# Context values spread over the feed-forward layer, rows turned in fp32, and three orders of work moved

### What is the reference?

```python
# stage 1: unit-length rows of every head, correlation, fitness, softmax, causal
g = (layernorm(x) @ Wg.T + bg)                      # 16 heads of 8
corr = g . g / (|g_i| |g_j| + 1e-8)                 # then mask, (corr + 1) / 2
fitness = 1 / ((mean_j corr + 0.5) * sum_i 1 / (mean_j corr + 0.5))
x = x + softmax(masked(corr * fitness)) @ v @ Wo.T + bo
# stage 2
x = x + cross_attention(layernorm(x), ctx)          # rotary, 16 heads
# stage 3: one scale for all of x, one for all of h
def act_fake_quant(x, clip):
    scale = sigmoid(clip) * max(abs(x)) / 127
    return clip(round(x / scale), -128, 127) * scale
xq = act_fake_quant(layernorm(x), clip_x)
h = act_fake_quant(silu(xq @ q(w_gate).T) * (xq @ q(w_up).T), clip_down)
x = x + h @ q(w_down).T                             # 352 hidden values
# stages 4 to 6
x = x + causal_attention(layernorm(x))
x = x + latent_attention(ctx, layernorm(x), mask)   # k, v from layernorm(ctx) @ Wkv, 8 heads of 64
x = x + fp6_linear(layernorm(x), weight, bias)
```

### What does the change do?

Prologue: the loads are issued in another order; batches 8 to 15 are normalised on ScalarE and not on VectorE; the row lengths and unit rows are made first for batches 0 to 3 and then for the rest, the second logarithm and exponential standing at slot -5 of the first attention; of the four blocks of unit rows the last two are made in slots -1 and 1; the clearing of `vz` and `gz` goes from GpSimd to ScalarE; `unread` goes from 37 matmuls to 14; the quantising of the down weights goes to slot -2.

Feed-forward: the normalised rows are turned in fp32 (`turned_rows`, into the free quarter of `big`) before the scale is known, and quantised after it, so that the bf16 transposes and their copies between quantising and the gate and up matmuls are gone; the clearing of the last part of `hT` goes from GpSimd to ScalarE; the context's value rows are made 1 to 4 ahead of the maximum of x in one bank (before: in two), 5 to 8 one in each block, 9 to 11 behind the blocks (before: 10 and 11).

Causal attention: ScalarE's copy of the second turned row stands behind the head masks in slot -3; the fifth quantised block of h stands in slot -1 (before: in slot 0 or earlier); the four parts of the fp6 quantising of the last weights go from slots -2 to 4 to slots 16 to 22.

```diff
--- before.py
+++ after.py
         silu = [flat_l[:, i * 512:(i + 1) * 512] for i in range(CH)]
-        xq32 = flat_l[:, 1536:2048].rearrange("p (k d) -> p k d", k=4)
-        xqb = [flat_l[:, 2048 + i * 256:2304 + i * 256].bitcast(bf16).rearrange("p (k d) -> p k d", k=4) for i in range(2)]
-        xqT = flat_l[:, 2560:2816].bitcast(bf16)
+        xT32 = [big[:, CH, 512 * g:512 * (g + 1)] for g in range(G)]
+        xq32 = flat_l[:, 1536:2048]
+        xqT = [flat_l[:, i:i + 256].bitcast(bf16) for i in (2048, 2304, 2560, 3200)]
...
                 if j == 0:
                     sp.dma_start(ident[:, :], ident_in).then_inc(s_("in_a"), 16)
+                elif j == 1:
                     sp.dma_start(sqa_sb[:, :, :], sq_a).then_inc(s_("in_a"), 16)
                     sp.dma_start(col_sb[:, :], cols).then_inc(s_("in_a"), 16)
+                    sp.dma_start(head_sb[:, :], head_in).then_inc(s_("in_a"), 16)
                     sp.dma_start(rowa_sb[:, :, :], rows_a).then_inc(s_("in_a"), 16)
-            sp.dma_start(head_sb[:, :], head_in).then_inc(s_("in_a"), 16)
...
             def prologue():
                 pe.wait_ge(s_("in_a"), IN_A)
-                for j in range(5):
-                    if j < 4:
-                        pe_until.wait_ge("p_xn", j + 1)
-                        pe_until.wait_ge("p_xnT", j - 1)
-                        for k in range(4):
-                            last = transpose(M[j % 2][:, k * T:(k + 1) * T], xn_all[:, 4 * j + k, :], ident[:, :])
-                        last.then_inc(s_("p_T"), 1)
-                    if j > 0:
-                        pe_until.wait_ge("p_xnT", j)
-                        for k in range(4):
-                            last = put((halfA + halfB)[j - 1][:, k * D:(k + 1) * D], xnT[:, 4 * j - 4 + k, :], SQ["a0_g"])
-                        last.then_inc(s_("p_g"), 1)
+
+                def turned(j):
+                    pe_until.wait_ge("p_xn", min(j + 1, 2))
+                    pe_until.wait_ge("p_xa", j - 1)
+                    pe_until.wait_ge("p_xnT", j - 1)
+                    for k in range(4):
+                        last = transpose(M[j % 2][:, k * T:(k + 1) * T], xn_all[:, 4 * j + k, :], ident[:, :])
+                    last.then_inc(s_("p_T"), 1)
+
+                def projected(j):
+                    pe_until.wait_ge("p_xnT", j + 1)
+                    for k in range(4):
+                        last = put((halfA + halfB)[j][:, k * D:(k + 1) * D], xnT[:, 4 * j + k, :], SQ["a0_g"])
+                    last.then_inc(s_("p_g"), 1)
+
+                turned(0)
+                projected(0)
+                turned(1)
+                turned(2)
+                projected(1)
+                turned(3)
+                projected(2)
+                projected(3)
                 pe_until.wait_ge("p_bv", 1)
                 put(OB[:, 0:D], bvcol[:, :], SQ["a0_o"]).then_inc(s_("p_bo"), 1)
-                pe.wait_ge(s_("in_b"), IN_B)
-                unread(16)
-                pe_until.wait_ge("p_nn", 1)
-                unread(9)
...
                     if -8 < u < -3:
-                        unread(3)
+                        unread((6, 0, 0, 8)[u + 7])
...
-                pe_until.wait_ge("v_out", n if n >= 12 else n - 1 if n < 5 else n)
+                pe_until.wait_ge("v_out", n if n > 1 else 0)
                 put(bank, ctx[:, n, :], lwkv[:, INNER:]).then_inc(s_("v_v"), 1)
...
             def hidden_layer():
-                for n in range(1, 5):
-                    ctx_value(n, M[n % 2][:, :])
+                def turned_rows(g):
+                    pe_until.wait_ge("x_xn", 4 * g + 4)
+                    pe_until.wait_ge("b_xT", g)
+                    for k in range(4):
+                        last = transpose(M[0][:, k * T:(k + 1) * T], xn_all[:, 4 * g + k, :], ident[:, :])
+                    last.then_inc(s_("b_T"), 1)
+
+                pe_until.wait_ge("x_vz", B)
+                pe_until.wait_ge("x_rope", B)
+                pe_until.wait_ge("v_cT", G)
+                pe_until.wait_ge("v_out", 1)
+                for g in range(G - 1):
+                    ctx_value(1 + g, M[1][:, :])
+                    turned_rows(g)
+                ctx_value(G, M[1][:, :])
                 whole_max(M[2], sc[:, 4:5], "b_amax", "b_arow", "b_atop", "b_gmax")
+                turned_rows(G - 1)
                 pe_until.wait_ge("b_scales", 1)
-                ctx_value(5, M[2][:, :])
                 for g in range(G):
                     pe_until.wait_ge("b_xq", g + 1)
-                    pe_until.wait_ge("b_xqT", g)
                     if g == 0:
                         pe_until.wait_ge("v_out", 5)
-                    wide = M[0][:, :].bitcast(bf16)
-                    for k in range(4):
-                        last = transpose(wide[:, k * T:(k + 1) * T], xqb[g % 2][:, k, :], identb[:, :])
-                    last.then_inc(s_("b_T"), 1)
-                    ctx_value(6 + g, M[2][:, :])
-                    pe_until.wait_ge("b_xqT", g + 1)
                     for c in range(CH):
                         m = LAST if c == CH - 1 else 128
                         pe_until.wait_ge("b_h", (g - 1) * CH + c + 1)
                         if g == 0:
                             pe_until.wait_ge("x_x", B)
                             pe_until.wait_ge("x_P", NU)
-                        put(BB[2 * c][0:m, :], wguT[:, c, 0:m], xqT[:, :])
-                        put(BB[2 * c + 1][0:m, :], wguT[:, CH + c, 0:m], xqT[:, :]).then_inc(s_("b_gu"), 1)
-                for n in (10, 11):
+                            pe_until.wait_ge("b_xT", G)
+                        put(BB[2 * c][0:m, :], wguT[:, c, 0:m], xqT[g])
+                        put(BB[2 * c + 1][0:m, :], wguT[:, CH + c, 0:m], xqT[g]).then_inc(s_("b_gu"), 1)
+                    ctx_value(5 + g, M[2][:, :])
+                for n in (9, 10, 11):
...
+            def roots(i, part):
+                act_until.wait_ge("p_nn", i + 1)
+                a(nt1[:, part], n2[:, part], ACT.Ln).then_inc(s_("p_ln"), 1)
+                if i:
+                    nc.scalar.preload_act_table_set("exp_and_others")
+                act_until.wait_ge("p_ln", 2 * i + 1)
+                a(rlen[:, part], nt1[:, part], ACT.Exp, scale=-0.5).then_inc(s_("p_ln"), 1)
+
             def prologue():
                 nc.scalar.preload_act_table_set("natural_log_exp_and_others")
+
+                act_until.wait_ge("halves", 1)
+                for t in vz + gz:
+                    a(t[:, :, :].rearrange("p g e -> p (g e)"), halves[:, 0:1].broadcast_to([128, 640]), ACT.Copy, scale=0.0)
                 act.wait_ge(s_("in_a"), IN_A)
-                for j in range(4):
+
+                def turned(j):
                     act_until.wait_ge("p_T", j + 1)
                     a(xnT[:, 4 * j:4 * j + 4, :], M[j % 2][:, :].rearrange("p (k t) -> p k t", k=4), ACT.Copy)\
                         .then_inc(s_("p_xnT"), 1)
-                for j in range(4):
+
+                def normalised(j):
+                    act_until.wait_ge("p_rs", j + 1)
+                    for b in range(4 * j, 4 * j + 4):
+                        last = a(xn_all[:, b, :], x_res[:, b, :], ACT.Identity, scale=rs[:, b, 1:2], bias=rs[:, b, 0:1])
+                    last.then_inc(s_("p_xa"), 1)
+
+                def squares(j):
                     act_until.wait_ge("p_gc", j + 1)
                     act_until.wait_ge("p_n2", j - 1)
                     a(sqr[j % 2][:, :], ghat[:, 4 * j:4 * j + 4, :].rearrange("p b d -> p (b d)"), ACT.Square)\
                         .then_inc(s_("p_sq"), 1)
+
+                turned(0)
+                normalised(2)
+                squares(0)
+                turned(1)
+                normalised(3)
+                roots(0, slice(0, 64))
+                turned(2)
+                squares(1)
+                turned(3)
+                squares(2)
+                squares(3)
                 a(sc[:, 0:2], col_sb[:, COLS.index("clip_x"):COLS.index("clip_x") + 2], ACT.Exp, scale=-1.0)\
                     .then_inc(s_("clip_exp"), 1)
...
+                    if ua == 0:
+                        roots(1, slice(64, 4 * 64))
...
                 ctx_turned(3)
                 act_until.wait_ge("a_v", B)
                 act_until.wait_ge("a_Y", B)
-                for n in range(5):
-                    ctx_valued(n, M[n % 2][:, :])
+                ctx_valued(0, M[0][:, :])
+                a(hT[:, CH - 1, :].rearrange("p (b t) -> p b t", t=128), repeated(ident[:, :], B), ACT.Copy, scale=0.0)\
+                    .then_inc(s_("h_clear"), 1)
+                for g in range(G):
+                    ctx_valued(1 + g, M[1][:, :])
+                    if g == G - 1:
+                        nc.scalar.preload_act_table_set("silu_and_others")
+                    act_until.wait_ge("b_T", g + 1)
+                    a(xT32[g], M[0][:, :], ACT.Copy).then_inc(s_("b_xT"), 1)
                 act_until.wait_ge("b_scales", 1)
```

(160 more changed lines are left out.)

9 lines of the change are left out of this document (2 added, 7 removed).

### Where does the old version spend its time?

The page is one execution under the profiler, slowest core; times in us unless marked ns, Lnnn a source line. Parts: engine busy times, 40 slices in busy tenths (PEclk is TensorE's granted clock), DMA queues, the critical chain, the costliest instruction groups (busy, mean ns, idle before and its releaser), DMA issues.

```text
span 753.8 us, 21891 instructions
## 1 busy us (share of the span) xinstructions
PE 688.1 (91%) x8586; PEld 455.8 (60%) x8592; DVE 596.2 (79%) x1457; ACT 420.1 (56%) x888; POOL 308.6 (41%) x484
## 2 busy tenths in 40 slices
PE   4799999988999999778999998999999999999995
PEld 3355565555667665324666655676677777676673
DVE  7848999987899996687998755478888877778874
ACT  2356566533444444646878786555656565655640
POOL 5226666657445542503464412133323332233331
PEclk9979999999999999979999999999999999999998
DMA  9100000000000000321000000000000001000000
GB/s 278 64 1 3 3 2 3 2 2 2 3 2 2 3 2 2 115 85 58 3 3 3 2 3 2 16 15 18 19 20 19 18 18 31 24 20 19 18 5 11
DMA packets 13257, 17.39 MB, mean 23 GB/s; under 512 B 1698, under 2 KB 7778, under 8 KB 13028
## 3 DMA queue, kind: packets, MB, share of 16 engines
q1 hardware_dynamic: 13156, 15.99, 6.9%
HBM read 10.68 MB, written 5.31 MB: 21 GB/s over the span
## 4 chain that ended last, share of the span: by engine, by line
DVE 44%; PE 43%; issue 6%; ACT 3%; POOL 2%; DMA 1%; SPq 0%; DVEq 0%; ACTq 0%; POOLq 0%
PE sA L297 13%; PE OB L297 13%; PE M L297 10%; DVE mx L1561 6%; DVE big L1523 4%; DVE xn_all L1395 3%; DVE l L1725 3%; DVE rden L1487 3%; PE sB L297 2%; DVE lmx L1685 2%; DVE f L1379 2%; DVE stats L1391 2%; DVE mm_hl L1568 2%; PE M L699 2%; DVE fitr L1541 2%
## 5 line engine op out<-in xcount | busy, mean ns | idle before, releaser
L1186 POOL TENSOR_SCALAR rs<-mom 128x1 f32<-128x1 f32 (+1 forms) x100 | 19.4, 194 | 239.8 <-DVE mom L1392 233.7
L1561 DVE TENSOR_REDUCE mx<-sA 128x8 f32<-128x1024 f32 x64 | 78.1, 1220 | 16.8 <-PE sA L297 15.5
L929 ACT ACTIVATE probs<-sB 128x1024 f32<-128x1024 f32 x64 | 65.8, 1027 | 37.4 <-PE sB L297 36.4
L1321 POOL TENSOR_TENSOR big<-big,lr 128x512 f32<-128x512 f32 x48 | 50.4, 1077 | 63.9 <-ACT lr L1089 63.9
L297 PE MATMUL sA<-zz,qk 32*128 32x512 f32 x256 | 74.0, 649 | 0.2
L297 PE MATMUL sB<-zz,qk 32*128 32x512 f32 x256 | 74.0, 651 | 0.0
L1190 POOL TENSOR_TENSOR rs<-rs,halves 128x1 f32<-128x1 f32 (+1 forms) x100 | 57.6, 576 | 8.3
L297 PE MATMUL OB<-probs,vz 128*32 128x128 f32 x1536 | 51.9, 275 | 3.6 <-DVE oT L1491 2.5
L911 ACT ACTIVATE probs<-big 128x1024 f32<-128x1024 f32 x32 | 33.7, 1054 | 34.9 <-DVE big L1523 34.9
L297 PE MATMUL OB<-probs,izero 128*32 128x128 f32 x1536 | 51.1, 274 | 0.0
L1685 DVE TENSOR_REDUCE lmx<-sA 128x4 f32<-128x1024 f32 x32 | 38.7, 1210 | 15.0 <-PE sA L297 15.0
(11 more groups left out here) (302 smaller groups left out, 1861.9 us busy)
## 6 DMA issues: line engine op xcount, KB each, us to landing
ctx_v<-xnT SPq DMA_DIRECT2D x8, 260.0 KB, 2.1
ctx_v<-ghat SPq DMA_DIRECT2D x8, 260.0 KB, 2.0
xnT<-ctx_v SPq DMA_DIRECT2D x8, 260.0 KB, 2.8
ghat<-ctx_v SPq DMA_DIRECT2D x8, 260.0 KB, 2.8
x_res<-x_dram SPq DMA_DIRECT2D x4, 256.0 KB, 4.6
wide_sb<-wide_in_dram SPq DMA_DIRECT2D x1, 1024.0 KB, 5.8
out_dram<-x_res SPq DMA_DIRECT2D x16, 64.0 KB, 2.6
lwkv<-l_wkv_dram SPq DMA_DIRECT2D x1, 512.0 KB
```

The costliest lines, as they stand in the source:

```text
L929: a(half_of(probs_of(ph, c), u), sB[:, :].rearrange("p (h t) -> p h t", t=T), ACT.Exp, scale=SCALE)\
L1321: p.tensor_tensor(qkn[n % 2][:, k, :].rearrange("p (h e) -> p h e", e=LD), qkr[n % 2][:, k, :].rearrange("p (h e) -> p h e", e=LD), spanne ...
L1561: v.tensor_reduce(mx[hf][:, :], sA[:, :].rearrange("p (h t) -> p h t", t=T), AX.X, ALU.max)\
```

### How long did it take before?

| What | Before |
|---|---|
| Median of 3 runs | 751.87 us (748.53 to 756.35) |
| Profiled execution: its time, its span | 755.54 us, 753.8 us |
| TensorE matmul busy (PE) | 688.1 us, 91% of the span |
| VectorE busy (DVE) | 596.2 us, 79% |
| ScalarE busy (ACT) | 420.1 us, 56% |
| GpSimd busy (POOL) | 308.6 us, 41% |
| Chain that ended last, by engine | DVE 44%, PE 43%, issue 6%, ACT 3% |
| Mean granted TensorE clock | 0.974 |

### What did the forecast say?

It took the prologue as a serial chain through VectorE and the four feed-forward blocks as bound by VectorE. Prologue 4.5 won, feed-forward 1.5 lost, causal ramp 0.5 won: 3.5 us faster, 748 us, range 740 to 754.

### What happened to the run time?

The kernel needs nearly the same time, 0.48% more.

The changed kernel takes 755.53 us (median of 20 runs, 751.75 to 757.64) against 751.14 us before (20 runs, 748.14 to 758.57). The ratio is 1.0048, with a 95% interval of 1.0026 to 1.0070: slower by about half a per cent. The profiled execution of the changed kernel took 752.62 us, with a span of 750.9 us; it is one of its three fastest runs, while the profiled execution of before, at 755.54 us, is one of the slower ones of its kernel. The two traces must therefore not be subtracted from end to end: the mean granted clock was 0.974 in that of before and 0.986 in that of the changed kernel. Stretch by stretch, with the granted clock beside each, they can be compared.

The account below looks back on a forecast made before the run.

Parts of the forecast that it names:

- The prologue, forecast 4.5 us faster: Prologue: batches 0 to 3 first gives 5.5 us, less 1 us for down weights and unit rows moved into the ramp.
- the first tanh: End of prologue: behind the second logarithm, exponential and table load it would start near 26 us, 5.5 us earlier than 31.57.
- The feed-forward layer, forecast 1.5 us slower: Feed-forward: maximum of x leaves later, first silu 0.7 us later, second maximum delayed about another 1 us; sum 1.5 us lost.
- the missing transposes and copies: Feed-forward head: they give back most of the maximum of x's delay (308.6 instead of 304.97), leaving first silu 0.7 us later.
- the third value row behind the blocks: Feed-forward end: three value rows instead of two behind the four blocks delay the second maximum by about another 1 us.
- the last norm: Before the feed-forward layer: without GpSimd's 1.80 us clear beside it, the 1.79 us norm wins about 1.5 us.
- The causal attention, forecast 0.5 us faster: Causal ramp: taking the fp6 work out gives about 1 us, the steady slots take part back; 0.5 us won.
- VectorE's 15.24 us of 19.00 in the ramp: Causal ramp: VectorE's busy time, from which taking out the fp6 work was to give about 1 us.
- too few idle matmuls: Ramp and feed-forward: 23 fewer unread matmuls keep the granted clock low, the feed-forward chain loses 4 us or more, giving 757 us.

### Why was the prediction wrong?

The forecast was 748 us, 3.5 us or a little more below the 751.87 us known then, with 754 us as the upper end. The kernel took 755.53 us, against 751.14 before: 4.4 us slower in the median, 3.6 by the ratio of 1.0048. Below, "at equal clock" is the difference from before after a fit of 138 runs of eight kernels with one slope, 0.53 us for each 0.001 of the mean granted clock.

**The main cause is the changed feed-forward layer.** With this part alone the kernel took 754.98 us, 3.1 us more than before at equal clock (2.4 to 3.8). The traces show the same 3.1 us when the granted clock was 1.00 in both between the maximum of x and the first silu: from the last maximum of the cross attention to the first quantised block of h it took 40.56 us with the new code, and 37.42 with the old code in the kernel that has only the causal part changed. TensorE turns the maximum of x only behind value rows of the context and turned blocks, and the maximum of h behind a third value row. The second cause is the fp6 work (the quantising of the last weights), moved into full slots of VectorE: moved alone it cost 1.7 us (1.0 to 2.4). The first alone undoes the 2.5 us that the prologue won, and the second most of it.

In sum, the changed prologue alone is 2.5 us faster at equal clock, the changed feed-forward layer alone 3.1 us slower and the changed causal attention alone 1.8 us slower. That is 2.4 us, and the whole change measured 2.2 us (1.7 to 2.8). The rest of the loss goes with the clock: the runs of the changed kernel had a mean granted clock of 0.9789 and the 52 runs of before timed beside the experiments 0.9816, which at that slope is 1.4 us. How much of it holds for the pair that was compared is not known, as the 20 runs of before timed beside the changed kernel have no clock on record.

**The prologue, forecast 4.5 us faster: right mechanism, too large.** The forecast put the first tanh near 26 us, 5.5 us earlier. It started at 28.01, 3.56 us before the 31.57 of before. It stood behind the second logarithm, the table load and the exponential, as forecast, but these began late. The logarithm started at 26.07, when VectorE had finished the second pair of bounds on the row lengths. Beside GpSimd's work with the head masks these two operations took 1.02 us each on 192 columns, where before they had taken 0.29 each on 256. That work of GpSimd began only at 23.82, since ScalarE copied the first turned rows at 23.20, 2.5 us after they were done, behind squares of later batches. The changed prologue alone won 2.5 us at equal clock.

**The feed-forward layer, forecast 1.5 us slower: right mechanism, half the size.** The step that was mis-sized is that the missing transposes and copies would give back most of the delay of the maximum of x, so that the first silu comes only 0.7 us later in sum. At full clock it comes 2.0 us later: 20.64 us after the last maximum of the cross attention, against 18.63 with the old code. VectorE waited 5.01 us for the turned maximum of x, and from the maximum to the first silu it took 8.84 us with the new code and 5.59 with the old one at full clock. The trace of before hid this, since its clock was 0.78 in that stretch, and the 6.96 us read from it are 1.4 us too long. The forecast also put 1 us on the third value row behind the blocks (and added 0.7 and 1 as 1.5). Between the maximum of h and the first quantised block it took 3.66 us, against 2.02 in the trace of before. With the third row away and the maximum of x put ahead of value rows 3 and 4, the kernel took 753.38 us, 1.1 us less than the feed-forward part alone at equal clock; the last stretch fell to 1.81 us and the stretch from the maximum of x to the first silu stayed at 8.82, as value row 5 and the copy of the last turned block behind a table load now stood ahead of the first gate matmul. The 1.5 us that the forecast expected from the last norm came: with GpSimd's clear of 1.80 us gone from beside it, it took 0.34 us instead of 1.79. The Trainium skill, in "Trainium Architecture — The Big Picture", section "What this means for kernel authors", says that VectorE and GpSimd contend for a shared port pair in SBUF through an exclusive lock. The trace agrees as far as it shows one: the norm beside the clear lasted about as long as the clear.

**The causal attention, forecast 0.5 us faster: the wrong sign, and the step that failed outright.** The forecast took VectorE's 15.24 us of 19.00 in the ramp as a sign that work removed there would be won, and that the later slots would take only part of it back. With only the fp6 work moved, the ramp from the first quantised block of h to the fifth maximum took 28.16 us against 28.17 before, at the same granted clocks, and 0.3 us was won up to the seventeenth. That work had filled waits of VectorE for TensorE. In slots 16 to 32 TensorE was busy 28.67 of 29.00 us and VectorE 22.02, so that VectorE had 0.44 us to spare in each half batch on average. With the work added VectorE was busy 28.13 of 30.50, and the move alone cost 1.7 us at equal clock (753.27 us against 750.79 measured beside it). Two of the four parts cost it: the distance between two maxima grew from 3.77 to 4.80 us where the part that takes 2.3 us stands, and from 3.77 to 4.33 where the part of 1.7 us stands. The other two, of 1.3 and 0.9 us, cost nothing. One small scalar operation of the fp6 work, on four columns, lasted 0.72 us in these slots and 0.17 in the ramp.

**The way to slower that was named, too few idle matmuls, was not the cause.** With all 37 put back the changed kernel took 757.07 us, slower still: 25 of them held TensorE for 5.56 us ahead of the first turned rows, and the mean clock, 0.9803, was no clear gain on 0.9789. In its trace TensorE stood at 1.2 GHz from 35 to 41 us, and in that of the changed kernel, without them, at 2.4.

**What stays open.** The kernel with two value rows behind the blocks is still 2.0 us slower than before at equal clock. Its stretch from the maximum of x to the first quantised block of h took 26.89 us; with the 11.80 us that the feed-forward part alone needs up to the maximum of x this would be 38.69, 1.3 us more than the 37.42 of the old code, and the other 0.7 us is not located. The cost of the causal part depends on how the clock is counted. At equal clock it is 1.8 us (1.1 to 2.5), but by its ratio of 1.0058 it is 4.4 us, more than that of the feed-forward part, as its runs had a mean clock of 0.9773. If the part itself lowers the clock, that belongs to its cost. The changed kernel too has more runs at a low mean clock, and the feed-forward part alone has not (0.9816). Where in those runs the clock is lost isn't shown. The 1.7 us of the moved fp6 work and the 0.8 us that the fifth quantised block adds between the first maxima sum to more than the 1.8 us of the whole part, though not more than its interval allows (up to 2.5).

### What carries over to other kernels?

Idle time of an engine in a ramp is the place to fill, not to empty. Here work of VectorE that filled its waits there cost at most 0.3 us, and moved to a steady stretch, where TensorE was 99% busy and VectorE 76%, it cost 1.5 to 1.7. Where such work must go into a steady stretch, cut it into parts that fit the spare time of one step. Where the maximum of a whole tensor leaves an engine through another engine's queue, count everything that stands in that queue ahead of it, and also everything ahead of the first work that needs the result. Before a stretch of a trace is used as the price of the old code, look at its granted clock: here 1.4 of 6.96 us were clock. When one change has several parts, build each part alone, for a gain in one can hide a loss in another.

### What did the runs show of the hardware?

The mean granted clock of one and the same kernel varies between executions: over 52 runs of before from 0.973 to 0.986, and its time with it, 755.0 us in the median of the ten runs at 0.977 or below, against 750.0 in the median of the thirteen at 0.983. In the profiled execution of before TensorE stood at 1.2 GHz for about half of the stretch below, though it was busy for 16.30 of its 18.00 us. In the profiled execution of the changed kernel, which is further on at these times, it ran at 2.4 GHz without a break. Windows of before, then of the changed kernel; after the stretch and its length come busy time (instructions) of PE, PEld, DVE, ACT, POOL, the granted clock (1.00 is 2.4 GHz, 0.50 is 1.2), DMA share and GB/s:

```profile
27.00:45.00 18.00, 16.30 (x114) 8.02 (x116) 9.46 (x21) 6.67 (x12) 3.45 (x3) 0.74 0.00 1
...
38.00:45.00 7.00, 7.00 (x58) 4.30 (x59) 0.92 (x3) 2.80 (x5) 0.00 (x0) 0.50 0.00 0
```

```profile
27.00:45.00 18.00, 15.50 (x182) 7.90 (x180) 15.26 (x30) 10.69 (x18) 3.78 (x4) 1.00 0.00 1
...
38.00:45.00 7.00, 6.19 (x82) 3.25 (x78) 6.69 (x15) 4.23 (x7) 2.74 (x3) 1.00 0.00 0
```

Ahead of the fall at about 36 us TensorE was busy 1.54 and then 1.26 of 2.00 us. In the kernel with the causal part alone, which has the same prologue, it was busy 1.31 of 2.00 us from 36 to 38, and the clock stayed at 2.4 GHz. So two single traces of these kernels can differ by several microseconds in one ramp by the clock alone: here the tanh of the fifth half batch came 8.17 us earlier in the changed kernel, and the first one only 3.56. In two other kernels that have the prologue of before, the feed-forward part alone and the causal part alone, the fifth came at 44.12 and 43.71 us and not at the 47.03 of before. The Trainium skill, in "TensorE: Matmul & The Clock Gate", section "What's actually happening", says that the gate has only two levels, 1.2 and 2.4 GHz, and that its observing runs free of the kernel's start. The first fits the rows; the second would explain such a scatter between executions, and no run here shows it.
